# First round of the expert-block loops written out, with the work of an odd last block moved inside the loop

### What does this kernel compute?

```python
# layer 0: several experts a token (top-p); hidden size 1024
h = relu(einsum('bth,ehf->betf', x, W1) + b1)
y = einsum('betf,efh->beth', h, W2) + b2
out = einsum('bte,beth->bth', gate, y)
# layer 1: one expert a token; hidden size 1024
h = gelu(xf @ W1[e] + b1[e]);  y = h @ W2[e] + b2[e];  out = y * gate
# layer 2: as layer 1, hidden size 512
...
# layer 3: 32 experts, top 6 (not touched here)
x = x + ffn(cond(x, ...), ...)       # for each of the four layers
```

### What was edited?

The first round is written out ahead of the loop, which now starts at 1. In the written-out round, ScalarE does block 1's `hidden` before block 2's `weights`, and VectorE does block 2's `w1_lo` after block 1's `w2_split` and `lows` and block 2's `x_lo`. In the loop, a round of a single block is now taken by the loop itself (`If(i < steps)`), so its `output` comes in its own round and not after the loop; the parts of the second block have conditions of their own.

```diff
 # TensorE
                 trans(0, 0)
                 hidden(0, 0, True)
-                with pe.Fori(0, STEPS[L]) as i:
-                    with pe.If(i < pairs):
-                        hidden(i, 1)
+                hidden(0, 1)
+                trans(1, 0)
+                output(0, 0)
+                hidden(1, 0)
+                trans(1, 1)
+                output(0, 1)
+                with pe.Fori(1, STEPS[L]) as i:
+                    with pe.If(i < steps):
+                        with pe.If(i < pairs):
+                            hidden(i, 1)
                         with pe.If(i + 1 < steps):
                             trans(i + 1, 0)
                         output(i, 0)
                         with pe.If(i + 1 < steps):
                             hidden(i + 1, 0)
+                        with pe.If(i < pairs):
                             with pe.If(i + 1 < pairs):
                                 trans(i + 1, 1)
-                        output(i, 1)
-                with pe.If(pairs < steps):
-                    output(pairs, 0)
+                            output(i, 1)
 # ScalarE
                 hidden(0, 0, True)
                 if L == 0:
                     weights(0, 1)
-                with act.Fori(0, STEPS[L]) as i:
+                hidden(0, 1)
+                xt(1, 0)
+                weights(1, 0)
+                weights(1, 1)
+                hidden(1, 0)
+                xt(1, 1)
+                with act.Fori(1, STEPS[L]) as i:
                     with act.If(i < pairs):
                         with act.If(i + 1 < steps):
                             weights(i + 1, 0)
                         hidden(i, 1)
                         ...
 # VectorE
-                with dve.Fori(0, STEPS[L]) as i:
-                    with dve.If(i < pairs):
+                w2_split(0, 1)
+                lows(1, 1)
+                x_lo(2, 0)
+                w1_lo(2, 0)
+                outputs(0, 0)
+                if L == 0:
+                    gate_column(1, 0)
+                w1_lo(3, 1)
+                w2_split(1, 0)
+                lows(2, 0)
+                x_lo(3, 1)
+                outputs(0, 1)
+                if L == 0:
+                    gate_column(1, 1)
+                with dve.Fori(1, STEPS[L]) as i:
+                    with dve.If(i < steps):
                         with dve.If(i + 1 < steps):
                             w1_lo(i * 2 + 2, 0)
-                        w2_split(i, 1)
-                        lows(i * 2 + 1, 1)
+                        with dve.If(i < pairs):
+                            w2_split(i, 1)
+                            lows(i * 2 + 1, 1)
                         ...
-                        outputs(i, 1)
-                        ...
-                with dve.If(pairs < steps):
-                    outputs(pairs, 0)
+                        with dve.If(i < pairs):
+                            outputs(i, 1)
+                            ...
```

More of the change, by code:

```diff
@@ L1403, in weights @@
                     e = act.value_load(slot, min_val=0, max_val=7)
-                    if not isinstance(q, int):
+                    again = not isinstance(q, int) or q >= 2
+                    if again:
                         act.wait_ge(s_hhi[L], NF * (q - 1) + H0[L])
@@ L1417, in xt @@
                     act.wait_ge(s_xps[L], q + 1)
-                    if not isinstance(q, int):
+                    if not isinstance(q, int) or q >= 2:
                         act.wait_ge(s_hps[L], NF * (q - 1) + H0[L])
@@ L1986, in blocks @@
                                 x_lo(i * 2 + 3, 1)
-                        outputs(i, 1)
-                        if L == 0:
-                            with dve.If(i + 1 < pairs):
-                                gate_column(i + 1, 1)
-                with dve.If(pairs < steps):
-                    outputs(pairs, 0)
+                        with dve.If(i < pairs):
+                            outputs(i, 1)
+                            if L == 0:
+                                with dve.If(i + 1 < pairs):
+                                    gate_column(i + 1, 1)
             def add_back(L, n0, dh, dl):
```

### What did one profiled run look like?

How to read it: one execution, slowest core, us unless ns; L and a number is a source line. 1 busy time by engine, 2 the same in 40 slices (tenths; PEclk the granted TensorE clock), 3 DMA queues, 4 the chain that set the end, 5 groups by cost and what they waited for, 6 DMA issues and landing times.

```text
span 1181.0 us, 26183 instructions
## 1 busy us (share of the span) xinstructions
PE 1020.3 (86%) x7745; PEld 967.1 (82%) x7745; DVE 911.6 (77%) x1565; ACT 641.6 (54%) x1388; POOL 552.1 (47%) x370
## 2 busy tenths in 40 slices
PE   6249999999999999999959749999859958889896
PEld 5239999999999999999956549998659946778785
DVE  7877888888888888888828768785748854867795
ACT  4227676767677767777615547672357625223321
POOL 1312888888888888888620044642047620000000
PEclk9568999999999999999976769999889979989998
DMA  7346787878787878787531267652368753030202
GB/s 212 116 170 206 225 242 217 246 228 243 216 250 224 246 215 247 227 246 215 145 62 37 70 225 259 231 186 83 105 218 257 238 161 114 14 90 24 95 14 72
DMA packets 84376, 203.50 MB, mean 172 GB/s; under 512 B 16626, under 2 KB 58114, under 8 KB 70754
## 3 DMA queue, kind: packets, MB, share of 16 engines
q1 hardware_dynamic: 60242, 159.35, 40.2%
q0 software_dynamic: 24080, 43.53, 15.3%
HBM read 168.36 MB, written 34.49 MB: 172 GB/s over the span
## 4 chain that ended last, share of the span: by engine, by line
PE 69%; DVE 11%; DMA 8%; issue 5%; ACT 3%; POOL 2%; POOLq 1%; SPq 1%; DVEq 0%; ACTq 0%
PE ps L821 22%; PE ps L822 21%; PE ps L823 21%; DMA y_rows<-w_raw,slot_rows 2%; PE ps L918 2%; DMA z_tok<-in_L_w 1%; PE ps L833 1%; DVE featA_lo L1671 1%; DVE hidden_lo L1671 1%; POOL w_raw L711 1%; DMA w_raw<-z_rows,slot_rows 1%; DMA z_tok<-y_rows 1%; DMA scratch<-in_L_w 1%; DVE x_tok L2000 1%; DMA z_rows<-z_tok 1%
## 5 line engine op out<-in xcount | busy, mean ns | idle before, releaser
L1435 ACT ACTIVATE hidden_f<-ps,b_block 128x256 f32<-128x256 f32 x472 | 240.8, 510 | 182.4 <-PE ps L823 179.6
L711 POOL DMA_INDIRECT x_tok<-z_gate_rows,slot_rows x86 | 236.1, 2745 | 121.7 <-DVE block_gates L1954 66.0
L1436 ACT ACTIVATE hidden_hi<-ps,b_block 128x256 fp32r<-128x256 f32 x472 | 242.6, 514 | 0.0
L821 PE MATMUL ps<-w_hi,featA_hi 128*128 128x256 f32 (+1 forms) x708 | 203.1, 287 | 9.5 <-DVE scratch L2349 6.3
L821 PE MATMUL ps<-featB_hi,hidden_hi 128*128 128x256 f32 x696 | 199.3, 286 | 7.1 <-issue 3.6
L822 PE MATMUL ps<-w_lo,featA_hi 128*128 128x256 f32 (+1 forms) x708 | 202.6, 286 | 0.0
L823 PE MATMUL ps<-w_hi,featA_lo 128*128 128x256 f32 (+1 forms) x708 | 202.5, 286 | 0.0
L822 PE MATMUL ps<-featB_lo,hidden_hi 128*128 128x256 f32 x696 | 195.8, 281 | 0.0
L823 PE MATMUL ps<-featB_hi,hidden_lo 128*128 128x256 f32 x696 | 195.2, 280 | 0.0
L1671 DVE TENSOR_TENSOR hidden_lo<-hidden_f,hidden_hi 128x512 fp32r<-128x512 f32 x272 | 175.2, 692 | 14.6 <-ACT hidden_hi L1436 13.3
L739 POOL DMA_INDIRECT x_rows<-w_raw,slot_rows x86 | 141.7, 1648 | 44.8 <-issue 25.0
(11 more groups left out here) (479 smaller groups left out, 2561.3 us busy)
## 6 DMA issues: line engine op xcount, KB each, us to landing
scratch<-in_L_w SPq DMA_DIRECT2D x53, 1024.0 KB, 5.2
z_tok<-in_L_w SPq DMA_DIRECT2D x32, 1024.0 KB, 8.2
x_tok<-in_L_w SPq DMA_DIRECT2D x21, 1024.0 KB, 5.0
b_block<-in_L_ffn_b POOLq DMA_DIRECT2D x65, 128.0 KB, 6.4
z_tok<-y_rows SPq DMA_DIRECT2D x12, 512.0 KB, 5.5
z_tok<-in_L_w SPq DMA_DIRECT2D x12, 512.0 KB, 5.3
scratch<-in_L_w SPq DMA_DIRECT2D x12, 512.0 KB, 5.2
z_rows<-z_tok SPq DMA_DIRECT2D x8, 512.0 KB, 2.9
```

The costliest lines, as they stand in the source:

```text
L711: gp.indirect_dma_start(XBL[L][:, k, tt, :], None, ZD if L else ZD0, bass.IndirectOffsetOnAxis(ap=TOK[:, q * BTT + tt:q * BTT + tt + 1], a ...
L821: nc.tensor.matmul(out, lh, rh, start=first, stop=False)
L1435: act.activation(HF[:, f // 2, part], ps, func, bias=b1)
L1436: act.activation(HTh[:, k, f // 2, part], ps, func, bias=b1).then_inc(s_hhi[L], 1)
```

### How fast was the old version?

| what | value |
|---|---|
| time, median of 3 | 1180.87 us |
| the profiled execution: time, span | 1182.63 us, 1181.0 us |
| mean granted clock of TensorE | 0.924 |
| TensorE busy | 1020.3 us (86%) |
| VectorE busy | 911.6 us (77%) |
| ScalarE busy | 641.6 us (54%) |
| GpSimd busy | 552.1 us (47%) |
| chain that ended last, by engine | PE 69%, DVE 11%, DMA 8%, issue 5%, ACT 3%, POOL 2% |

### Faster or slower?

The edit saved 0.59% of the run time.

The change makes the kernel faster: 1175.06 us (median of 5 runs, 1173.09 to 1178.4) against 1180.87 us, which is 5.8 us less. The ratio on record is 0.9941 with a 95% interval of 0.9921 to 0.9961; it isn't the quotient of these two medians, which is 0.9951, and would mean 7.0 us.

The account below looks back on a forecast made before the run. TensorE was taken to bound the block rounds of layers 0 and 1, leaving gaps at the loops' ends to win: 4.0 + 2.0 + 1.5 = 7.5 us, so 1173.4 us, range 1170 to 1178.5.

Parts of the forecast that it names:

- The largest term: End of layer 0: TensorE's idle gap and the slow clock behind it go; 4.0 of 5.0 us counted as won.
- the three terms: End of layer 0 4.0 us, start of layer 0 2.0, start of layer 1 1.5; 7.5 us in sum.
- The gap is the seven empty rounds, about 0.5 us each: End of layer 0: TensorE's 3.56 us idle before the odd block's output is empty rounds 21 to 27, about 0.5 us each.
- The clock drops behind it and costs 1.4 us: End of layer 0, after the idle gap: matmuls start 0.21 us apart instead of 0.12 for some 3 us, costing 1.4 us.
- 4.0 of 5.0 us, since the previous scatter holds the last one back: End of layer 0: output follows at once, but the previous scatter may delay the last a little; 4.0 of 5.0 us counted.
- 2.0 us in layer 0's first round, 1.5 in layer 1's: Starts: TensorE's waits of 1.83 and 2.91 us go, a smaller one on VectorE's low weights appears; 2.0 and 1.5 us won.
- Nothing in layer 2: Layer 2: TensorE waits for VectorE's low weights (2.07) and later GpSimd's scatters, so no gain was counted.
- The rival: Two added conditions cost TensorE 0.25 us in about 30 rounds, 7.5 us lost; kernel ends at 1184; slower given 0.06.

### Why was the prediction right?

The forecast was 1173.4 us in a range of 1170 to 1178.5, and the kernel took 1175.06 (1180.87 before). The main cause of the 5.8 us gained is the end of layer 0, where 4.66 us were won. There TensorE went through seven empty rounds of a loop with a constant count before it computed the output of an odd last block, and stood idle for 3.56 us. With the output moved into the loop the gap is gone, and from block 41's last bias addition to the load of the summed rows layer 0 takes 14.03 us instead of 18.69. With the loop bodies alone changed, and the first round left as it was, the kernel took 1178.78 us against 1183.33 (ratio 0.9963, 0.9946 to 0.998). With the first round alone changed it took 1182.59 (ratio 0.9993, 0.9976 to 1.0011). With seven more empty rounds in the kernel before it took 1188.38, and the gap was 8.70 us.

The largest term stood on the right cause. That the total came out near is in part luck: in the trace the three terms came to 6.6 us of the 7.5 forecast, and layer 2, counted as nothing, gave 2.6 back. The gain is also not one number: 5.8 us between the medians, 7.0 by the ratio on record (0.9941), and 9.0 between the medians when the same kernel was measured again (ratio 0.9923).

Point by point:

- "The gap is the seven empty rounds, about 0.5 us each": the cause was right, the size wasn't. Seven more empty rounds made the gap 8.70 us, so a round costs 0.73 us; by that about 1.6 us of the first seven run under matmuls issued before, an estimate. Dividing a visible gap by the number of rounds gave too little here; two gaps with different numbers of rounds give the price of one.
- "The clock drops behind it and costs 1.4 us": right, and a little more. The odd block's 48 matmuls took 7.4 us at a granted clock of 0.77 before and 5.6 at 1.00 without the gap.
- "4.0 of 5.0 us, since the previous scatter holds the last one back": right in kind. 5.35 us were saved on TensorE's side, the last scatter went out 0.9 us later behind its data because it waited for the one before, the load followed it 0.2 us sooner, and 4.66 us arrived at the load.
- "2.0 us in layer 0's first round, 1.5 in layer 1's": 1.70 and 0.23 in the profiled execution. The old waits, 1.83 and 2.91 us on ScalarE, went, and new ones of 0.87 and 2.02 on VectorE's low weights came. I had named that wait but not that the clock drops behind it as it did behind the old one: the next 49 matmuls took 7.3 us instead of 5.8. In a second execution of the same kernel the clock held, and the starts gained 2.5 us in layer 0 and 2.2 in layer 1, so the sizes are 1.7 to 2.5 us and 0.2 to 2.2. In the times the new order isn't seen at all: with the old order in the written-out round the kernel took 1175.37 us (ratio 0.9932, 0.9913 to 0.9951), with the new one the ratio was 0.9941 and, measured again, 0.9923. With VectorE's new wait taken away by another order, waits of 1.93 us in layer 0 and 2.10 in layer 1 took its place, on ScalarE: in layer 1 it stood 4.93 us at the next block's weights until they arrived, in layer 0 it waited for block 0's bias additions, which stand behind that split on VectorE's list. The ratio was 0.9933.
- "Nothing in layer 2": wrong, by 2.64 us the other way in the profiled execution. I counted 7.5 us in all; that execution shows 4.3 and the medians 5.8.
- The rival (two more conditions a round cost TensorE 0.25 us each round, 7.5 us in all, and the kernel ends at 1184): in layer 0, with 21 of the rounds, it doesn't happen. In 175 us of steady rounds TensorE got through 1484 matmuls before and 1483 after, and from block 3's transposes to block 41's last bias addition it is 478.64 us before and 478.70 after.

What stays open: layer 2 took 90.7 to 91.8 us in five executions with the new loop bodies and 88.3 to 88.9 in three with the old, whatever stood in the first round. That is 2 to 3 us given back. In four of the five TensorE waits some 2.4 us for gathers late in the layer, which none of the three has. The fifth, the one with VectorE's split moved, has no such wait; it loses its time at the layer's start, behind a wait of 3.37 us of its own. Why the gathers come late, and whether the added conditions bring it about, isn't shown, and no kernel with a condition added to one engine alone was run. Nor is the worth of writing out the round settled. With the new loop bodies it seems to be 3.4 us: 1175.37 us with the round written out in the old order, 1178.78 without it, on one chip. With the old bodies, and in the new order, it was 0.8 us with zero inside the interval.

### What carries over to other kernels?

A loop with a constant count and a condition inside isn't free where it has ended its work: whatever stands behind it waits for the empty rounds, here 0.73 us each. Put the last piece of work inside the loop, where it comes in its own round, and let the empty rounds run under the transfers that follow. When one wait in a start-up is taken away by reordering, look on every engine's list for what will wait next, for the same late transfers or for an item that now stands further down. Here three orders of the start, in kernels otherwise the same, had ratios of 0.9932, 0.9933 and 0.9923 to 0.9941.

### What did the hardware show that I had not expected?

- An empty round of TensorE's program cost 0.73 us, worked out from two gaps (3.56 us with 7 rounds, 8.70 with 14).
- A gap of 2.0 to 2.1 us of TensorE was followed by a granted clock of 0.77 over the next 49 matmuls in one execution and of 1.00 in another of the same kernel, 7.3 against 5.8 us. Gaps of 1.83 or 1.84 us in layer 0 were followed by 0.50 for 3.41 us in all three kernels that had them.
- Two more conditions a round left no trace in TensorE's steady rounds of layer 0: 1484 and 1483 matmuls in 175 us.
